# Mixture-of-experts feed-forward on one Trainium2 core: 31 token tiles with one expert each become 24 such tiles and 4 tiles with two experts each

### What is the reference?

```python
h = tok(x, W, b); h = concatenate([h, txt], axis=1)
h = h + attn(layernorm(h), ...)          # banded attention, 16 heads of 16
h = h + ffn(layernorm(h), W1, b1, W2, b2, Wr, br)

def ffn(x, W1, b1, W2, b2, Wr, br):      # E = 8, D = 256, F = 1024
    logits = x @ Wr + br
    idx = argmax(logits, axis=-1)
    gates = take_along_axis(softmax(logits), idx[..., None])[..., 0]
    for ei in range(8):
        h = gelu(xf @ W1[ei] + b1[ei], approximate=False)
        y = h @ W2[ei] + b2[ei]
        out = out + y * (gf * (idxf == ei))[:, None]
    return out
```

### What does the change do?

The stage now has 24 slots of 128 rows with one expert each (WHOLE) and 4 mixed slots, whose two halves of 64 rows have an expert each (MIXED). The first matmul of a mixed slot is made for each half with its own w1, with 64 columns in place of 128: 32 matmuls, and 8 w1 loads for the 4 slots. The second one has 64 of the 128 rows of hidT as weights for each half and 256 columns, and writes to partitions 0 to 63 or 64 to 127 of the same bank: 16 matmuls. The w2 of the lower half is loaded from DRAM into `w2_low` (two buffers in memory of the attention stage), 4 more loads of 1,024 KB. Gelu runs on 64 columns at a time, the addition of b2 on 64 partitions. Eight table entries (an expert and a first row for each half) are computed by VectorE in `halves_counted` and `halves_table`, spread between the first tiles of the stage.

```diff
-assert (LATE_TILES - 2) % 4 == 0
+WHOLE = TOK // 128
+MIXED = E // 2
+TILES = WHOLE + MIXED
+PAIRED = 4
+assert 2 * (WHOLE + PAIRED) >= (TOK + 63 * E) // 64 and PAIRED == MIXED and WHOLE % 8 == 0
...
+    c[:, C_HALF:C_HALF + 2 * MIXED] = 64 * (np.arange(2 * MIXED) % 2)
...
+        w2_low = [prob[:, :, :, :].rearrange("p a b n -> p (a b n)")[:, 0:FT * D],
+                  kz_odd[:, :, :, :, :].rearrange("p a b c n -> p (a b c n)")]
...
-            with sp.Fori(0, (SLOT_TILES - 8) // 8) as i:
+            with sp.Fori(0, (WHOLE - 8) // 8) as i:
                 for r in range(8):
 
                     next_w1(i * 8 + r + 1, (r + 1) % W1_SLOTS)
                     sp.wait_ge(scattered[r % 2], (i * 4 + r // 2 + 1) * 16)
                     tile_meta(i * 8 + r + 8, r)
-            for s in range(8 * ((SLOT_TILES - 8) // 8), SLOT_TILES - 8):
-                next_w1(s + 1, (s + 1) % W1_SLOTS)
-                sp.wait_ge(scattered[s % 2], (s // 2 + 1) * 16)
-                tile_meta(s + 8, s % 8)
-            for s in range(SLOT_TILES - 7, SLOT_TILES - W1_SLOTS):
-                next_w1(s, s % W1_SLOTS)
+            def halves_meta(m):
+                u = (WHOLE + m) % 8
+                sp.wait_ge(scattered[m % 2], ((WHOLE - 8 + m) // 2 + 1) * 16)
+                for half in range(2):
+                    at = WHOLE + 2 * m + half
+                    row = sp.value_load(tile_row[0:1, at:at + 1], min_val=0, max_val=TABLE - 64)
+                    sp.dma_start(tmeta[64 * half:64 * half + 64, u, :], table_dram[bass.ds(row, 64), :])\
+                        .then_inc(tmeta_in[u], 16)
+            for w in range(WHOLE - 3, WHOLE):
+                next_w1(w - W1_SLOTS, w % W1_SLOTS)
+            sp.wait_ge(halves_ready, 1)
+            def lower_w2(m):
+                wait(sp, down_done, WHOLE + m - 1 if m >= 2 else 0)
+                at = WHOLE + 2 * m + 1
+                e = sp.value_load(tile_expert[0:1, at:at + 1], min_val=0, max_val=E - 1)
+                sp.dma_start(w2_low[m % 2], w2[:, bass.ds(e, 1), :, :].rearrange("p a f d -> p (a f d)"))                    .then_inc(w2_low_in[m % 2], 16)
+            for m in range(2):
+                lower_w2(m)
+            for w in range(WHOLE, WHOLE + 2 * MIXED):
+                user = w - W1_SLOTS if w - W1_SLOTS < WHOLE else WHOLE + (w - W1_SLOTS - WHOLE) // 2
+                if w - WHOLE < MIXED:
+                    halves_meta(w - WHOLE)
+                sp.wait_ge(gelu_done, 2 * user + 2)
+                tile_w1(w, w % W1_SLOTS)
+                if w == WHOLE + W1_SLOTS + 1:
+                    lower_w2(2)
+            lower_w2(3)
...
-            with pe.Fori(0, (SLOT_TILES - 2 - EARLY_TILES) // 4) as i:
+            with pe.Fori(0, (WHOLE - 3 - EARLY_TILES) // 4) as i:
                 e = expert_of(i * 4 + EARLY_TILES)
                 for c in range(EARLY_TILES, EARLY_TILES + 4):
                     e = tile(i * 4 + c, c % 4, e)
-            e = expert_of(SLOT_TILES - 2)
-            e = tile(SLOT_TILES - 2, (SLOT_TILES - 2) % 4, e, ahead=False)
-            tile(SLOT_TILES - 1, (SLOT_TILES - 1) % 4, e, more=False, ahead=False)
+            def up_mixed(s):
+                r, m = s % 2, s - WHOLE
+                pe.wait_ge(tok_copied, s - 1)
+                for half in range(2):
+                    w = WHOLE + 2 * m + half
+                    pe.wait_ge(w1_in[w % W1_SLOTS], 16 * (w // W1_SLOTS) + 16)
+                for n in range(2):
+                    pe.wait_ge(gelu_done, 2 * s - 3 + n)
+                    for f in range(4 * n, 4 * n + 4):
+                        for half in range(2):
+                            c = (WHOLE + 2 * m + half) % W1_SLOTS
+                            lo = 128 * (f % 4) + 64 * half
+                            for k in range(2):
+                                last = mm(up_ps[r][n][:, lo:lo + 64],
+                                          w1_sb[:, c, k * FF + 128 * f:k * FF + 128 * f + 128],
+                                          tokT[:, r, k, 64 * half:64 * half + 64], start=(k == 0), stop=(k == 1))
+                    last.then_inc(up_done, 1)
+            def down_mixed(s):
+                r, m = s % 2, s - WHOLE
+                e = expert_of(WHOLE + 2 * m)
+                pe.wait_ge(y_ready, s)
+                pe.wait_ge(w2_low_in[m % 2], 16 * (m // 2) + 16)
+                for k in range(FT):
+                    if k % 4 == 0:
+                        pe.wait_ge(gelu_done, 2 * s + k // 4 + 1)
+                    mm(down_ps[0:64, 0:D], hidT[:, r, k, 0:64],
+                       w2_sb[:, bass.ds(e, 1), k, :].rearrange("p a n -> p (a n)"), start=(k == 0), stop=(k == FT - 1))
+                    last = mm(down_ps[64:128, 0:D], hidT[:, r, k, 64:128], w2_low[m % 2][:, k * D:k * D + D],
+                              start=(k == 0), stop=(k == FT - 1))
+                last.then_inc(down_done, 1)
+            e = expert_of(WHOLE - 3)
+            for s in range(WHOLE - 3, WHOLE - 1):
+                e = tile(s, s % 4, e)
+            pe.wait_ge(halves_ready, 1)
+            for s in range(WHOLE - 1, TILES):
+                if s + 1 < TILES:
+                    up_mixed(s + 1)
+                if s + 2 < TILES:
+                    turn_tokens(s + 2, (s + 2) % 4)
+                if s < WHOLE:
+                    down(s, s % 2, e)
+                else:
+                    down_mixed(s)
...
-            with act.Fori(1, SLOT_TILES // 4) as i:
+            with act.Fori(1, WHOLE // 4) as i:
                 for s in range(4):
                     for n in range(2):
                         gelu(i * 4 + s, s % 2, n, s)
-            for s in range(4 * (SLOT_TILES // 4), SLOT_TILES):
+            for s in range(WHOLE, TILES):
                 for n in range(2):
-                    gelu(s, s % 2, n, s % 4)
+                    act.wait_ge(up_done, 2 * s + n + 1)
+                    act.wait_ge(down_done, s - 1)
+                    for f in range(4 * n, 4 * n + 4):
+                        for half in range(2):
+                            c = (2 * (s - WHOLE) + half) % W1_SLOTS
+                            lo = 128 * (f % 4) + 64 * half
+                            last = a_(hidT[:, s % 2, f, 64 * half:64 * half + 64], up_ps[s % 2][n][:, lo:lo + 64],
+                                      ACT.Gelu, bias=w1_sb[:, c, 2 * FF + f:2 * FF + f + 1])
+                    last.then_inc(gelu_done, 1)
...
+            def write_tiles(first, n, ready):
+                v.tensor_copy(tile_expert[:, first:first + n], t_e[:, 0:n])
+                v.tensor_copy(tile_row[:, first:first + n], t_r[:, 0:n]).then_inc(ready, 1)
...
+                v.tensor_copy(t_cnt[:, :], t_num[:, :])
+                link(v.tensor_scalar(t_num[:, :], t_num[:, :], -64.0, None, ALU.add))
                 count_tiles()
+                v.tensor_copy(t_full[:, :], t_num[:, :])
+                link(v.tensor_scalar(t_x[:, :], t_cum[:, E - 1:E], float(WHOLE), 2.0, ALU.max, ALU.mult))
                 v.tensor_tensor(t_cum[:, :], t_cum[:, :], early_cum[:, :], ALU.subtract)
+                link(v.scalar_tensor_tensor(t_half[:, :], t_num[:, :], 128.0, t_cnt[:, :], ALU.mult, ALU.is_lt))
                 link(v.tensor_tensor(t_num[:, 0:E - 1], t_num[:, 0:E - 1], early_num[:, 1:E], ALU.subtract))
-                write_tiles(LATE_TILES, E * 24, EARLY_TILES, early_num[:, 0:1], tiles_ready)
+                n = WHOLE + PAIRED - EARLY_TILES
+                link(v.tensor_scalar(t_past[:, 0:n], slot_no[:, 0:n], t_cum[:, E - 1:E], 128.0, ALU.is_ge, ALU.mult))
+                place_tiles(n, E * 24, early_num[:, 0:1])
+                link(v.tensor_tensor(t_r[:, 0:n], t_r[:, 0:n], t_past[:, 0:n], ALU.add))
+                write_tiles(EARLY_TILES, WHOLE - EARLY_TILES, tiles_ready)
...
+            def halves_counted():
...
+                v.tensor_reduce(t_he[:, :], t_hge[:, :, 0:E - 1], AXX, ALU.add)
+                link(v.tensor_tensor(t_hx[:, :, :], t_hge[:, :, 0:E - 1],
+                                     t_half[:, 0:E - 1].rearrange("p (a e) -> p a e", a=1)
+                                     .broadcast_to([1, 2 * MIXED, E - 1]), ALU.mult))
+                link(v.tensor_reduce(t_hr[:, :], t_hx[:, :, :], AXX, ALU.add))
+                link(v.tensor_scalar(t_hr[:, :], t_hr[:, :], t_full[:, 0:1], 128.0, ALU.add, ALU.mult))
+                link(v.scalar_tensor_tensor(t_hr[:, :], t_hge[:, :, E - 1], 64.0, t_hr[:, :], ALU.mult, ALU.add))
+                link(v.scalar_tensor_tensor(t_hr[:, :], t_he[:, :], float(REGION), t_hr[:, :], ALU.mult, ALU.add))
...
+            def halves_table():
...
+                link(v.tensor_tensor(by_two(t_d[:, :]), twice(t_e), by_two(t_he[:, :]), ALU.subtract))
+                link(v.tensor_tensor(t_d[:, :], t_d[:, :], t_use[:, :], ALU.mult))
+                v.tensor_tensor(tile_expert[:, WHOLE:WHOLE + 2 * MIXED], t_he[:, :], t_d[:, :], ALU.add)
```

(103 more changed lines are left out.)

### What did one profiled run look like?

The page is one execution under the profiler, slowest core; times in us unless marked ns, Lnnn a source line. Parts: engine busy times, 40 slices in busy tenths (PEclk is TensorE's granted clock), DMA queues, the critical chain, the costliest instruction groups (busy, mean ns, idle before and its releaser), DMA issues.

```text
span 561.3 us, 17335 instructions
## 1 busy us (share of the span) xinstructions
PE 520.3 (93%) x6519; PEld 434.5 (77%) x6520; DVE 295.3 (53%) x899; ACT 257.4 (46%) x843; POOL 211.2 (38%) x299
## 2 busy tenths in 40 slices
PE   6889999989999999999987999899999999999992
PEld 3666877767677677776765788799999999999981
DVE  3666878958788778788886545211111111111120
ACT  1157575563764656656657743233333223322330
POOL 4740163461642735517544145412222222222211
PEclk9599999999999999999999999999999999999996
DMA  8472312214113132141287131875555555656100
GB/s 257 129 271 99 111 27 59 92 33 128 35 43 114 26 78 73 39 136 27 48 274 238 33 94 39 291 294 195 188 180 185 193 206 217 223 201 216 51 11 0
DMA packets 28564, 72.31 MB, mean 129 GB/s; under 512 B 10111, under 2 KB 16256, under 8 KB 23250
## 3 DMA queue, kind: packets, MB, share of 16 engines
q1 hardware_dynamic: 22786, 58.51, 32.5%
q0 software_dynamic: 4736, 11.31, 6.0%
q10 hardware_dynamic: 976, 1.58, 0.9%
HBM read 59.48 MB, written 10.59 MB: 125 GB/s over the span
## 4 chain that ended last, share of the span: by engine, by line
PE 65%; DVE 18%; ACT 6%; POOL 3%; issue 3%; DMA 2%; SPq 1%; DVEq 0%; POOLq 0%
PE bank L861 19%; PE bank L876 19%; PE bank L668 4%; ACT prob L963 4%; PE bank L654 3%; PE bank L673 3%; DVE nmax L1169 3%; PE bank L799 2%; PE bank L706 2%; PE bank L771 2%; PE bank L758 2%; PE bank L776 2%; DVE probT L1176 1%; PE bank L746 1%; POOL xhat L1473 1%
## 5 line engine op out<-in xcount | busy, mean ns | idle before, releaser
L963 ACT ACTIVATE prob<-bank,nmax 128x128 f32<-128x128 f32 (+1 forms) x384 | 123.6, 412 | 72.8 <-DVE nmax L1169 72.8
L1037 ACT ACTIVATE hidT<-bank,w_sb 128x128 f32<-128x128 f32 x248 | 70.9, 368 | 149.6 <-PE bank L861 149.6
L861 PEld LDWEIGHTS bank<-tokT,w_sb 128*128 128x128 f32 x992 | 115.6, 192 | 3.4 <-ACT prob L963 1.0
L861 PE MATMUL bank<-tokT,w_sb 128*128 128x128 f32 x992 | 116.3, 275 | 1.5 <-DVE probT L1176 0.8
L876 PE MATMUL bank<-w_sb,hidT 128*128 x496 | 112.8, 380 | 2.8 <-DVE y_sb L1413 2.8
L876 PEld LDWEIGHTS bank<-w_sb,hidT 128*128 128x128 f32 x496 | 91.7, 190 | 14.8 <-issue 3.7
L1169 DVE TENSOR_REDUCE nmax<-bank 128x2 f32<-128x256 f32 (+1 forms) x192 | 76.4, 459 | 19.7 <-PE bank L758 16.5
L1574 POOL DMA_INDIRECT out<-y_sb,tmeta x31 | 31.1, 1003 | 139.5 <-DVE y_sb L1413 138.6
L668 PE MATMUL bank<-xT,wqkv_sb 128*128 128x128 f32 x384 | 55.5, 290 | 3.7 <-DVE r_old L1163 1.6
L1317 DVE COPY tokT<-bank 128x256 f32<-128x256 f32 x29 | 12.3, 423 | 87.0 <-PE bank L826 86.9
L668 PEld LDWEIGHTS bank<-xT,wqkv_sb 128*128 128x128 f32 x384 | 48.9, 200 | 9.0 <-DVE r_old L1163 2.8
(11 more groups left out here) (189 smaller groups left out, 730.2 us busy)
## 6 DMA issues: line engine op xcount, KB each, us to landing
w_sb<-in_w SPq DMA_DIRECT2D x31, 1028.0 KB, 4.8
w_sb<-in_w SPq DMA_DIRECT2D x8, 1024.0 KB, 5.7
rows_scratch<-hx SPq DMA_DIRECT2D x48, 128.0 KB, 2.4
w_sb<-in_patches SPq DMA_DIRECT2D x1, 2304.0 KB, 8.4
h<-in_txt SPq DMA_DIRECT2D x32, 64.0 KB, 2.2
b_bc<-in_b SPq DMA_DIRECT2D x1, 1024.0 KB, 10.2
w_sb<-in_dist SPq DMA_DIRECT2D x1, 896.0 KB, 9.4
w_sb<-in_w_tok ACTq DMA_DIRECT2D x2, 384.0 KB, 4.7
```

The lines of the kernel that those rows point to most:

```text
L861: last = mm(up_ps[r][n][:, 128 * (f % 4):128 * (f % 4) + 128], w1_sb[:, c, k * FF + 128 * f:k * FF + 128 * f + 128], tokT[:, r, k, :], sta ...
L963: last = a_(prob[:, k % 2, g, c], S[g][:, c], ACT.Exp, bias=nmax[:, g, i:i + 1])
L1037: last = a_(hidT[:, r, f, :], up_ps[r][n][:, 128 * (f % 4):128 * (f % 4) + 128], ACT.Gelu, bias=w1_sb[:, c, 2 * FF + f:2 * FF + f + 1])
```

### What were the times without the change?

| | |
|---|---|
| median of 3 runs | 562.89 us (561.8 to 563.25) |
| profiled execution | 563.14 us, span 561.3 us |
| TensorE matmul (PE) busy | 520.3 us, 93% |
| TensorE weight load (PEld) busy | 434.5 us, 77% |
| VectorE / ScalarE / GpSimd busy | 53% / 46% / 38% |
| 380 to 540 us: PE busy in each 20 us | 20.00 us, granted clock 1.00 |
| same stretch: DMA | 42 to 217 GB/s, busy share 0.14 to 0.62 |
| one w1 load of 1,028 KB, issue to landing | 4.8 us (median of 31) |

### Faster or slower?

New time over old: 0.9901, so faster.

The kernel after the change takes 559.94 us (median of 20 runs, 556.02 to 566.08), the kernel before, measured beside it, 565.14 us (561.8 to 568.6). The medians differ by 5.2 us. The ratio is 0.9901 with a 95% interval of 0.9872 to 0.9931: faster by 1.0%. It leaves out the three slowest of the 20 runs after (564.37 us and up), which count as slow runs. The profiled execution after took 558.15 us with a span of 556.3 us, 5.0 us less than the span before.

A forecast was written before the change was run, and what follows sets the result against it. TensorE, never idle from 380 to 540 us, was taken to bound the stage. The sum was 562.9 − 7.2 (slots exchanged) + 1.5 (layout changes, last loads) = 557.2 us, range 554.5 to 562.5.

The forecast's parts named there:

- seven whole slots go: TensorE, late slots of the stage: seven whole slots of 7.25 us each are removed, 50.7 us less.
- the w1 matmuls of a mixed slot take 7.2 us: TensorE, mixed slots: 64 records at 0.112 us, paced by weight loads, so half the columns save nothing; 7.2 us a slot.
- the w2 matmuls of the two halves overlap: TensorE, mixed slots: w2 matmuls double but write to separate partition halves and run side by side, 3.46 us a slot.
- The price set against it: Attention stage, TensorE: 64 columns priced at 56 ns, half of 0.112 us; records seen 14 ns apart, so four groups overlapped.
- 1.5 us are lost: Mixed slots: an estimated 1.5 us lost to changes of layout between the two kinds of matmul and the last loads.
- A gain of 7.2 us: TensorE, whole stage: 50.7 us removed less 43.5 us for four mixed slots of 10.9 us, a gain of 7.2 us.
- 3 MB in about 11 us: Loads for the third and fourth mixed slots, ordered after the first's w2 matmuls: a short wait is possible, no separate size.
- the longer table work of VectorE and the finer gelus of ScalarE fall into idle time: VectorE's longer table work and the finer gelus in the stage: absorbed by idle time, no term in the sum.

### Why was the prediction right?

The time fell because four mixed slots (128 rows, two experts) of 11 us each take the place of seven whole ones (128 rows, one expert) of 7.25 us on TensorE, which over the last seven slots of the kernel before was idle for only 0.7 us, ahead of the last w2 matmuls; and a mixed slot costs only 11 us because its two halves' w2 matmuls run side by side. With the same matmuls ordered one half after the other, those of a slot took 6.24 us in place of 3.60, and the kernel took 568.89 us, ratio 1.0067 (1.0041 to 1.0092) to the kernel before: the whole gain, and more, hangs on that order. The forecast was 557.2 us from 562.9, a ratio of 0.990; measured were 559.94 us against 565.14, ratio 0.9901 (0.9872 to 0.9931).

1. Forecast: seven whole slots go, each worth 7.25 us. Right, as far as tested. The kernel before with its last four slots, and the rows in them, left out took 536.18 us against 565.03, 7.2 us a slot (ratio 0.950, 0.9466 to 0.9535), and the distance from the last slot's w1 matmuls to the last w2 matmul's end stayed at 11.6 us.

2. Forecast: the w1 matmuls of a mixed slot take 7.2 us, since weight loads set their pace and half the columns save nothing. Right: 64 records of 64 columns took 7.09 us in the trace. When the same 64 records were given 128 columns, they took 7.14 us and the kernel 558.43 us. A whole slot's 32 records of 128 columns take 3.57 us, so 0.111 to 0.112 us a record in all three cases. That it is the weight load, and not a fixed cost of any record, no run tested by itself; the matmuls of the attention stage speak for it. There, on four partition groups side by side, records with 17 columns of weights and 64 moving columns started every 0.056 us in each group, so a fixed cost of a record is at most half of the 0.111 us. The Trainium skill, "TensorE: Matmul & The Clock Gate", section "LDWEIGHTS (loading the stationary operand)", says that a load's time goes by the columns of the weights, P / 1.2 ns, by which an estimate for 128 is 107 ns; the trace agrees within 5 ns, with 111 to 112 ns from start to start.

3. Forecast: the w2 matmuls of the two halves overlap and take 3.46 us. Right: an upper and a lower record started within 0.01 us of each other and most pairs 0.21 to 0.22 us apart, 3.60 us in all with the change to the next slot. The evidence ahead of the change was in the attention stage, where eight records on four partition groups started in every 0.11 us. The price set against it, 56 ns for one record of 64 columns, was taken as half of 0.112 us for 128 columns, a pace that the step before had put down to weight loads and so could not be halved. A quarter of the 0.216 us of records with 256 columns gives 54 ns, which the argument could have used, and the 0.056 us in each group say the same; the conclusion stands. It carried over from 64 columns on four groups of 17 partitions to 256 columns on two groups of 64. The Trainium skill, "TensorEngine Tiling (Array Packing)", section "Key Properties", has it that different tiles can load and multiply in parallel and that a change of tiling mode drains the engine. The traces agree with the first, by the pairs above. With the second they agree in so far as changes cost time; a drain itself is not seen. The transposes are followed by the first half-width record 0.32 us after their start, and by a full-width one after 0.22 (0.21 in the last whole slot), and the last pair by the next slot's records after 0.31 in place of 0.21 us. That is 0.2 us a mixed slot for these two; the first record after a change is also followed by the next one some 0.05 us later than usual.

4. Forecast: 1.5 us are lost to changes of layout (between matmuls with 128 and with 64 columns of weights) and to the last loads. This step missed: the term was too small. A gain of 7.2 us was forecast in the stage ahead of this term, and 55.1 − 50.2 = 4.9 us came, so 2.3 us were lost. The wait for a w1 load ahead of the fourth mixed slot is 1.9 us of them. The prediction named the place, but put it down to 3 MB in about 11 us, one of which takes 4.8 us alone. The cause was the order of the queue. The w1 loads of the fourth slot stood behind a w2 load that waits for the end of the first mixed slot's w2 matmuls, 3.2 us later than their own buffers came free. With those two loads ordered first, the wait was gone and the stage took 48.3 us in place of 50.2, though the same 3 MB were moved in a like stretch, 11.5 us from the first order to the last landing (557.78 us, ratio 0.9866, 0.9837 to 0.9894). Whether the later order or the sharing of the DMA queues with that w2 load weighed more, the runs do not tell: the later of the two w1 loads landed 9.8 us after its order, and 6.9 us after it when the two went first. What is left, about 0.4 us (48.3 against the 55.1 − 7.2 = 47.9 that the forecast without this term gives), is put down to the changes of layout, less what the w1 matmuls gained at 7.09 in place of 7.2 us a slot; that is read from the traces, and no run isolates it.

5. Forecast: the longer table work of VectorE and the finer gelus of ScalarE fall into idle time. Right: the table was ready 1.3 us later, and at 372 us TensorE was at the same point within 0.01 us. The gelus of half a slot's hidden columns took 1.74 us in place of 1.14, and TensorE did not wait for one of them in the mixed slots.

That the ratio came out as forecast owes something to chance: the term of the fourth step was 0.8 us too small in the traces, and the ratio's interval, 3.3 us wide, cannot show an error of that size.

### What carries over to other kernels?

Cost a matmul stage by counting its records and reading their distance from start to start in the same trace, at two column counts if there are any. Where the distance is the same, as here at 0.111 us for 64 and 128 columns, columns are free and a split along them doubles the time. Matmuls that write to separate partition groups can be issued in alternation and then cost nearly as much as one (3.60 us for both halves here, 3.46 for one full-width set); issued group after group they cost nearly the sum (6.24). In a queue that issues in order, put the load whose wait ends first ahead of the one whose wait ends last, and compare stages, not spans, when two executions differ by a few us elsewhere.

### What did the hardware show that was not expected?

With the halves ordered one after the other, the records did not keep wholly to that order: the last four of the upper half and the first four of the lower one ran as pairs (upper at 516.71, 516.92, 517.14 and 517.36 us, lower at 516.71, 516.98, 517.20 and 517.41), although all of the upper half's come first in the program. So the first record on the free partition group started ahead of three that stood before it, and no more: 24 of the 32 ran alone, and the other three mixed slots show the same. Where such matmuls cannot be alternated one by one, short runs on each group might overlap as well; that was not tried.

The distance from start to start of float32 records with 128x128 weights was 0.111 to 0.113 us at 8, 64 and 128 columns, while the length that the trace gives for one of 64 or 128 columns was 275 ns. One pace covers a factor of 16 in columns. It ends soon after: at 256 columns the distance was 0.216 us. If that distance is all due to columns, half of it, 0.108 us, is an estimate for 128, so 128 columns are about the most that come free here.
